# Second attention in pairs of key tiles, guard copy and output normalisation one query tile later, layer normalisations on ScalarE

## What was changed

On TensorE the second attention goes over key tiles two at a time: scores of both, both halves of the maximum scores, then values of both; the guard turn, the output turn and the slots come at the end of the pair that holds their tile. VectorE's guard copy moves from before the second pair of maxima to behind it, and the output normalisation from before the third pair to behind it. The eight normalising operations go from VectorE, (x - mean) * rstd, to ScalarE, x * rstd + shift, with shift = -mean * rstd made by two more small operations on GpSimd.

```diff
--- before.py
+++ after.py
@@ -305,7 +305,9 @@
         mv = sb("mv", [P, TT, 2])
         var = sb("var", [P, TT])
         rstd = sb("rstd", [P, TT])
+        shift = sb("shift", [P, TT])
         eps_t = sb("eps_t", [P, TT])
+        minus = sb("minus", [P, TT])
         power = sb("power", [P, TT])
 
 
@@ -358,7 +360,7 @@
         guard_in = [sem(f"guard_rows_loaded{i}") for i in range(RING)]
         guard_out = [sem(f"guard_rows_cleared{i}") for i in range(RING)]
         score_mm, exp_done, pv_mm, pv_ev = sem("scores"), sem("exponentials"), sem("values_added"), sem("values_copied")
-        att_out, p_var = sem("attention_stored"), sem("variance_eps")
+        att_out, p_var, p_inv = sem("attention_stored"), sem("variance_eps"), sem("inverse_deviation")
         x1_rdy, x1_out, xh_rdy = sem("x1_ready"), sem("x1_stored"), sem("x_hat_ready")
         sd_rdy, rt_rdy = sem("variance_ready"), sem("deviation_ready")
         y_rdy, y_out = sem("output_ready"), sem("output_stored")
@@ -728,7 +730,10 @@
                 pool.wait_ge(sd_rdy, no + 1)
                 pool.tensor_tensor(var[:, :], mv[:, :, 1], eps_t[:, :], ALU.add).then_inc(p_var, 1)
                 pool.wait_ge(p_var, no + 1)
-                pool.tensor_tensor(rstd[:, :], var[:, :], power[:, :], ALU.pow).then_inc(rt_rdy, 1)
+                pool.tensor_tensor(rstd[:, :], var[:, :], power[:, :], ALU.pow).then_inc(p_inv, 1)
+                pool.tensor_tensor(shift[:, :], mv[:, :, 0], minus[:, :], ALU.mult).then_inc(p_inv, 1)
+                pool.wait_ge(p_inv, no * 2 + 2)
+                pool.tensor_tensor(shift[:, :], shift[:, :], rstd[:, :], ALU.mult).then_inc(rt_rdy, 1)
 
             def body(seg):
                 if seg.name == "first":
@@ -794,7 +799,21 @@
             def halves(dst, i):
                 return dst[:, 512 * i:512 * i + 512]
 
+            def normalise(no, src, dst, rdy):
+
+                act.wait_ge(rt_rdy, no + 1)
+                for t in range(TT):
+                    ins = act.activation(dst[:, t, :], src[:, t, :], ACT.Identity, bias=shift[:, t:t + 1],
+                                         scale=rstd[:, t:t + 1])
+                ins.then_inc(rdy, 1)
+
             def step(seg, name, i):
+                if name == "norm2":
+                    normalise(norm_no(seg, 0), zt, x1, x1_rdy)
+                if name == "norm3":
+                    normalise(norm_no(seg, 1), x1, xh, xh_rdy)
+                if name == "norm5":
+                    normalise(norm_no(seg, 2), fin_in, y_sb, y_rdy)
                 if name == "spread":
 
                     if i == 0:
@@ -905,17 +924,18 @@
             dve.memset(ones_t[:, :], 1.0).then_inc(c_vec, 1)
             dve.memset(eps_t[:, :], EPS).then_inc(c_vec, 1)
             dve.memset(power[:, :], -0.5).then_inc(c_vec, 1)
+            dve.memset(minus[:, :], -1.0).then_inc(c_vec, 1)
             dve.wait_ge(c_pool, 8)
             dve.tensor_copy(ident_b[:, :], ident[:, :]).then_inc(c_vec, 1)
             dve.tensor_copy(iota_u[:, :], iota_i[:, :]).then_inc(c_vec, 1)
             dve.tensor_copy(iota_p[:, :], iota_pi[:, :]).then_inc(c_vec, 1)
             dve.tensor_scalar(lane[:, 1:2], lane[:, 0:1], 7, None, ALU.bitwise_and).then_inc(c_vec, 1)
-            dve.wait_ge(c_vec, 8)
+            dve.wait_ge(c_vec, 9)
             for r in range(ROUNDS - 1):
                 dve.tensor_scalar(digit[:, r:r + 1], lane[:, 1:2], SHIFTS[r], None, ALU.logical_shift_left).then_inc(c_vec, 1)
 
             dve.tensor_scalar(digit[:, ROUNDS - 1:], lane[:, 1:2], 1, None, ALU.min).then_inc(c_vec, 1)
-            dve.wait_ge(c_vec, 8 + ROUNDS)
+            dve.wait_ge(c_vec, 9 + ROUNDS)
             dve.nop().then_inc(c_rdy, 1)
             dve.memset(keys[ROWS:KP, :, :], 0.0).then_inc(c_pad, 1)
             dve.memset(queries[ROWS:KP, :, :], 0.0).then_inc(c_pad, 1)
@@ -1095,13 +1115,6 @@
                     ins = dve.bn_aggr(mv[:, t, :], stats[:, t, :])
                 ins.then_inc(sd_rdy, 1)
 
-            def normalise(no, src, dst, rdy):
-                dve.wait_ge(rt_rdy, no + 1)
-                for t in range(TT):
-                    ins = dve.tensor_scalar(dst[:, t, :], src[:, t, :], mv[:, t, 0:1], rstd[:, t:t + 1],
-                                            ALU.subtract, ALU.mult)
-                ins.then_inc(rdy, 1)
-
             def split_k2(seg):
 
                 dve.wait_ge(y_read, seg.y("k2", 1) + 1)
@@ -1119,18 +1132,11 @@
                     split_k2(seg)
                 elif name == "norm1":
                     statistics(seg, zt)
-                elif name == "norm2":
-
-                    normalise(norm_no(seg, 0), zt, x1, x1_rdy)
                 elif name == "stats2":
                     dve.wait_ge(x1_rdy, seg.other + 1)
                     statistics(seg, x1)
-                elif name == "norm3":
-                    normalise(norm_no(seg, 1), x1, xh, xh_rdy)
                 elif name == "norm4":
                     statistics(seg, fin_in)
-                elif name == "norm5":
-                    normalise(norm_no(seg, 2), fin_in, y_sb, y_rdy)
 
             def finish(seg, name, i):
                 t0 = 4 * i
@@ -1217,14 +1223,14 @@
                     if ahead:
                         maximum(seg, u + AHEAD, 0)
                     slot(seg, 2 * u)
+                    if ahead:
+                        maximum(seg, u + AHEAD, 1)
                     if seg.has(u + 1):
                         guard_copy(seg, u + 1)
                     if ahead:
-                        maximum(seg, u + AHEAD, 1)
+                        maximum(seg, u + AHEAD, 2)
                     if u > 0:
                         norm_outputs(seg, u - 1)
-                    if ahead:
-                        maximum(seg, u + AHEAD, 2)
                     slot(seg, 2 * u + 1, [lambda: maximum(seg, u + AHEAD, 3)] if ahead else [])
                 norm_outputs(seg, n - 1)
 
@@ -1493,17 +1499,20 @@
             def second_layer(seg):
                 n = L2.units
                 for u in range(n):
-                    for kt in range(TT):
-                        scores(seg, u, kt)
-                        values_behind(seg, u, kt)
+                    for k0 in range(0, TT, 2):
+                        pair = (k0, k0 + 1)
+                        for kt in pair:
+                            scores(seg, u, kt)
                         if seg.has(u + AHEAD):
-                            max_scores(seg, u + AHEAD, kt // 2, (kt % 2,))
-                        if kt == 3 and seg.has(u + 1):
+                            max_scores(seg, u + AHEAD, k0 // 2)
+                        for kt in pair:
+                            values_behind(seg, u, kt)
+                        if k0 == 2 and seg.has(u + 1):
                             turn_guard(seg, u + 1)
-                        if kt == 4 and u:
+                        if k0 == 4 and u:
                             turn_outputs(seg, u - 1)
                         for j, at in enumerate(seg.slot_kt):
-                            if kt == at:
+                            if at in pair:
                                 slot(seg, u * seg.slots + j)
                 values_behind(seg, n, 0)
                 values_behind(seg, n, 1)
```

## What the kernel has to compute

```python
# first attention: 16 heads of 8; only the 204 queries of largest norm in each head attend
top_idx = top_k(norm(Q, axis=2), 204)
out_sel = softmax(Q_sel @ K.T / sqrt(8)) @ V          # the other rows are zero
x1 = layernorm(x + scatter(out_sel) @ Wo.T + bo)
# second attention: 8 heads of 16, weights cut to m = 128 >> e rows for token segment e
xn = layernorm(x1) * norm_w + norm_b
q, k, v = per-segment projections of xn[..., :m]
attn_out = softmax(q @ k.T * 128 ** -0.5) @ v
y = per-segment attn_out[..., :m] @ o_w[:m, :m] + o_b, zero-padded, + x1
out = layernorm(x1 + y)
```

## The kernel as it stood

| what | before |
|---|---|
| median of 3 runs | 1301.12 us (1298.15 to 1304.15) |
| the profiled execution | 1300.3 us, span 1298.6 us, mean granted clock 0.872 |
| busy over the span | PE 1001.5, DVE 1002.3, ACT 658.7, POOL 366.4 us |
| 1100 to 1200 us (second attention): busy | PE 98.4, DVE 73.4, ACT 61.2, POOL 0.2 us, granted clock 1.00 |
| maximum scores' reduce (DVE), 700 to 1270 us | 495 operations, 681 ns mean, 320.6 us |
| wait of DVE for the turned guard rows, 700 to 1270 us | 71.8 us in 48 waits |
| chain of waits, whole span | PE 48%, DVE 31%, issue 11%, ACT 5% |
| one guard transfer in the chain of waits | issued at 1128.07 us, landed 1130.19 us |

### One profiled run, no edit

How to read it: one execution, slowest core, us unless ns; L and a number is a source line. 1 busy time by engine, 2 the same in 40 slices (tenths; PEclk the granted TensorE clock), 3 DMA queues, 4 the chain that set the end, 5 groups by cost and what they waited for, 6 DMA issues and landing times.

```text
span 1298.6 us, 29872 instructions
## 1 busy us (share of the span) xinstructions
PE 1001.5 (77%) x10052; PEld 451.6 (35%) x10052; DVE 1002.3 (77%) x2729; ACT 658.7 (51%) x1165; POOL 366.4 (28%) x342
## 2 busy tenths in 40 slices
PE   0417676576756767488788999989898998999995
PEld 0213334343433434244443333333232342333332
DVE  6487998579986799679976877769776787677872
ACT  0433435843366524755444566655465554566663
POOL 2525931349122671235600122001500015000000
PEclk9997868686778867689878999999898998999997
DMA  1111121130211212122232113131042110411110
GB/s 33 49 49 62 45 83 53 39 105 32 101 42 53 79 41 94 39 80 94 72 140 83 34 45 121 47 103 51 18 148 81 55 51 25 140 54 64 35 50 17
DMA packets 50721, 84.65 MB, mean 65 GB/s; under 512 B 8049, under 2 KB 21376, under 8 KB 50560
## 3 DMA queue, kind: packets, MB, share of 16 engines
q1 hardware_dynamic: 50560, 82.60, 19.3%
HBM read 42.76 MB, written 26.87 MB: 54 GB/s over the span
## 4 chain that ended last, share of the span: by engine, by line
PE 48%; DVE 31%; issue 11%; ACT 5%; DMA 2%; POOL 1%; SPq 1%; DVEq 0%; POOLq 0%; ACTq 0%
PE vbank L1351 14%; PE mbank L1321 13%; PE sbank L1339 9%; DVE mx_halves L1035 5%; ACT q_slots L805 3%; PE ybank L1260 3%; DVE max_sb L1031 3%; DVE sel_t L1020 3%; PE xbank L1284 3%; DVE sel L1011 2%; DVE cmp L963 1%; DVE fin_in L1101 1%; PE ybank L1427 1%; DVE stats L1091 1%; DVE found L975 1%
## 5 line engine op out<-in xcount | busy, mean ns | idle before, releaser
L770 ACT ACTIVATE probs<-sbank 128x512 f32<-128x512 f32 (+1 forms) x768 | 435.7, 570 | 369.5 <-PE sbank L1339 362.1
L1035 DVE TENSOR_REDUCE mx_halves<-mbank 128x1 f32<-128x512 f32 (+1 forms) x640 | 413.2, 681 | 66.8 <-PE mbank L1321 65.1
L1321 PE MATMUL mbank<-keys,queries 128*128 128x512 bf16 (+1 forms) x768 | 307.2, 428 | 45.5 <-DVE mx_halves L1035 42.0
L1351 PE MATMUL vbank<-probs,values 128*32 128x128 f32 (+1 forms) x6144 | 330.4, 290 | 8.2 <-ACT pv_sb L792 5.9
L1339 PE MATMUL sbank<-queries,keys 128*128 128x512 bf16 (+1 forms) x768 | 300.4, 392 | 46.1 <-ACT probs L770 28.7
L722 POOL TENSOR_SCALAR sel<-iota_u,pos_col 128x204 bf16<-128x204 bf16 x240 | 196.4, 836 | 275.3 <-DVE pos_col L1001 143.9
L1351 PEld LDWEIGHTS vbank<-probs,values 128*32 128x32 f32 x6144 | 126.5, 111 | 283.5 <-ACT probs L770 169.1
L729 POOL TENSOR_TENSOR var<-mv,eps_t 128x8 f32<-128x8 f32 x12 | 2.4, 201 | 533.5 <-DVE mv L1095 533.5
L1321 PEld LDWEIGHTS mbank<-keys,queries 128*128 128x128 bf16 (+1 forms) x768 | 76.2, 111 | 181.0 <-issue 100.8
L1031 DVE TENSOR_SCALAR_CACHE_REDUCE max_sb<-max_sb 102x512 bf16<-102x512 bf16 x128 | 82.7, 679 | 53.9 <-ACT max_sb L786 53.8
L1339 PEld LDWEIGHTS sbank<-queries,keys 128*128 128x128 bf16 x768 | 78.2, 102 | 85.2 <-ACT probs L770 35.8
(11 more groups left out here) (143 smaller groups left out, 948.2 us busy)
## 6 DMA issues: line engine op xcount, KB each, us to landing
pos_b<-positions SPq DMA_DIRECT2D x32, 408.0 KB
k_parts<-k_part SPq DMA_DIRECT2D x48, 256.0 KB, 2.9
keys<-k_parts SPq DMA_DIRECT2D x64, 192.0 KB, 2.6
values<-v_all SPq DMA_DIRECT2D x32, 256.0 KB, 2.8
q_parts<-q_part SPq DMA_DIRECT2D x24, 256.0 KB, 2.7
queries<-q_parts SPq DMA_DIRECT2D x32, 192.0 KB, 2.9
values<-v_all SPq DMA_DIRECT2D x32, 128.0 KB, 2.6
attention<-att SPq DMA_DIRECT2D x7, 512.0 KB, 3.4
```

The costliest lines, as they stand in the source:

```text
L770: act.activation(probs[:, kt % RING, 0:L.nq], sbank[kt % 2][:, 0:L.nq], ACT.Exp, scale=L.scale).then_inc(exp_done, 1)
L1035: dve.tensor_reduce(to, mbank[(2 * q + c) % M_BANKS][0:L.qw, :], AX_X, ALU.max).then_inc(max_red, 1)
L1321: pe.matmul(mbank[(2 * q + c) % M_BANKS][0:L.qw, :], queries[:, s, c0:c0 + L.qw], keys[:, s, c * 512:c * 512 + 512], start=True, stop=True ...
L1351: ins = pe.matmul(vbank[VW * g:VW * g + VW, 0:w], values[:, s, c:c + VW], probs[:, kt % RING, g * w:g * w + w], start=(kt == 0), stop=(kt ...
```

## Measured

The kernel now needs 3.0% less time.

| | before | after |
|---|---|---|
| median | 1300.19 us (1298.15 to 1304.15, 4 runs) | 1264.3 us (1260.89 to 1266.23, 4 runs) |
| ratio, with its 95% interval | 1 | 0.9701 [0.9672, 0.973] |
| span of the profiled execution | 1298.6 us | 1259.2 us |
| second attention: from the last turn of the first attention's outputs to the last turn of its own, on TensorE | 583.0 us | 542.9 us |
| a unit without a slot step, turn of the outputs to turn of the outputs | 7.64 us | 6.38 us |

A forecast was written before the change was run, and what follows sets the result against it. TensorE was taken to bound the second attention, busy 90 to 98% of nearly every stretch. Pairs gain 59 us, less 13 for guard rows and 6 for normalisations and coupling: 40 us, so 1,261 us, range 1,240 to 1,286.

The forecast's parts named there:

- The price of a step into the values, 0.23 us: TensorE, second attention: one excursion into the f32 values costs 0.23 us beyond its work; pairs spare one in two.
- The clean unit, 6.7 us: Second attention: a unit of one query tile and 8 key tiles falls from 7.63 to about 6.7 us.
- 6.5 us a unit: VectorE's need in the second attention: eight reduces at 0.65 to 0.68 us and the small operations.
- 59 us for TensorE's pairs: TensorE, second attention: 256 pairs of key tiles gain 0.23 us each at full clock, 59 us.
- Guard rows too late in each unit, 13 us: Later guard copy lets the next unit's first scores start at about 6.9 us, not 6.7; 64 x 0.2 = 13 us or more back.
- no gain, perhaps 3 us lost: Normalisations moved from VectorE to ScalarE: 5 to 6 us of stall a query batch on either engine, perhaps 3 us lost.
- The size of one operation: One normalising operation on ScalarE takes 0.27 us, estimated from a copy of the same size; eight make 2.2 us.
- The 6.2 us of one on VectorE: Time of one normalisation on VectorE, from one group that took 18.7 us for 24 operations.
- The sum: Whole kernel: 59 us for pairs, less 13 for guard rows, less 6 for normalisations and slot-step coupling, leaves 40 us gained.

## Review

### Why the prediction was right, and where only its sum was

The prediction said 1261 us, 1240 to 1286, and faster. The kernel takes 1264.3 us, ratio 0.9701 [0.9672, 0.973].

**Main cause.** TensorE passes between full-width and narrow matmuls half as often, and VectorE's operations stand in an order that lets it. The second attention fell from 583.0 to 542.9 us; a unit (one head and 512 queries) without a slot step (projections, normalisations and the like of neighbouring batches) fell from 7.64 to 6.38 us. Both halves are needed: with the pairs alone the kernel took 1296.53 us and such a unit still 7.63 us; VectorE's order added to that, and nothing else, gave 1268.07 us and 6.38 us. The whole change with key tiles one at a time took 1289.06 us and 7.36 us.

**The price of a step into the values, 0.23 us: right.** It was read as 0.31 + 0.36 - 0.22 - 0.22 us from the timeline. With all else changed, key tiles one at a time still take 0.89 us each, and two in a pair 1.55 us; 2 x 0.89 - 1.55 is 0.23 us. What the prediction left open is what makes it. With values and probabilities in bf16 the values still start 0.31 us after the scores, and in the kernel before the turn of the outputs, f32 like the values and over 128 columns like them but with full-width weights, starts 0.22 us after the maximum scores (1135.16 against 1134.94 us). So it goes with the width of the weights. The Trainium skill says in "TensorEngine Tiling (Array Packing)", under "Key Properties", that changing the tiling mode drains TensorE. The trace agrees as far as it goes: it shows the way in 0.09 us longer (0.31 against 0.22 us), and not a drain itself.

**The clean unit, 6.7 us: too long.** It is 6.38 us. The prediction counted the four spared steps (0.92 us) and not that the guard turn (the small transpose that brings the row maxima to the queries), narrow itself, moved from between full-width matmuls to behind the values, where the weights are narrow already. It went from 0.25 us to 0.03 us. That, a wait of 0.12 us ahead of a unit's first values that went down to 0.02 us, and 0.04 us more for the turn of the outputs (a transpose too) make the 0.28 us which the kernel with one key tile at a time still gains. The prediction also gave VectorE 6.5 us a unit; in such a unit of the kernel after (1190.58 to 1196.96 us) it is busy 5.99 us and TensorE all 6.38 us.

**The whole gain was put on TensorE: the step that failed.** The prediction took 59 us for TensorE's pairs and named VectorE's order only as a price, since the guard rows come later. With the pairs alone the gain was 0.4%, because VectorE stood 0.84 and 0.72 us a unit for the turns with reduces ready behind, and TensorE then stood 1.2 us a unit for empty banks. The order was a condition of the gain: 28 us with the pairs there. A sign of it was to be seen before, VectorE's 71.8 us of waits for the guard rows, 2.1 us after.

**Guard rows too late in each unit, 13 us: near in size, not in place.** A unit of 6.38 us has no such wait of TensorE's matmuls. Over the whole kernel the scores, matmul and weight load together and no time counted twice, waited 7.1 us for guard transfers in 5 places before and 16.0 us in 22 after, about 9 us more. More than half of it, 8.6 us, is six waits in units whose guard rows were issued 0.5 to 1.1 us after they were ready, behind the loads of a unit in the same queue.

**Normalisations, "no gain, perhaps 3 us lost": right alone, open in the whole.** The size of one operation was wrong, 0.27 us predicted and 0.48 us measured, so a normalisation keeps ScalarE busy 3.2 us (its eight operations overlap) and not 2.2; the copy it was read from takes neither scale nor bias from memory. The Trainium skill, "ScalarE: Activation LUTs", "What ACT_TABLE_LOAD costs", gives 186 ns + 0.833 ns an element, and about 93 ns more for each of scale and bias that comes from memory: an estimate of 479 ns for 128 elements with both. The measured 482 ns agrees. Moved alone, the normalisations made the kernel 0.34% slower [0.08%, 0.6%]. Within the change the one profile of each says 7 us faster, a fastest run against a slowest, while the intervals of the times overlap (1264.3 and 1268.07 us). The 6.2 us of one on VectorE was a mean of unlike ones: the output's normalisation took 8.3 us the first two times, while GpSimd split the next projections, and 2.1 us the third. With pairs and order, the two units around those first two took 27.9 and 27.3 us with the normalisations on VectorE, and 20.4 and 21.7 us with them on ScalarE; the whole second attention differs by only 7 us, so other units gave part of that back.

**The sum came out by two errors that cancel.** 1.26 us for 64 units would be 80 us, not 59. Of it 40 us and not 19 were given back: 26 units that took 7.6 to 7.75 us before gained 21.3 us where 1.26 us each would be 33, the other 38 only 18.9 us where it would be 48. That the total fell within 4 us of the forecast is luck in this part. In the unit where the value projections stand, both middle batches lost (10.87 to 17.73 us, 11.21 to 15.94 us). ScalarE there stands up to 5.8 us for a unit's loads (timeline of the kernel after):

```profile
934.78 0.60 ACT L863 ACTIVATE v_all<-ybank 128x512 f32<-128x512 f32 x1 [5.78 <-DMA queries<-q_parts]
```

Putting that step one slot later removed this wait and left the second attention at 542.6 us: the scores then stood 2.82 us for guard rows issued 3 us late behind the loads of a unit. The step was not what limited that unit alone; behind it stands the one queue with all of its transfers. In the whole change too the guard rows of that unit were issued 3.0 us after they were ready (928.18 us). That a second queue would give it back was not tried.

### What to carry to other kernels

Read the start-to-start distances of neighbouring matmuls by shape: where narrow and full-width weights alternate, group the narrow ones, and put other narrow matmuls (small turns) beside them. A producer that hands over twice as much half as often needs its consumer's small operations moved behind the batch, or the consumer waits for them with work ready and gives the gain back (here 1296.53 us without that, 1268.07 us with it). An engine freed by one part of a change shows the next shared thing, here a transfer queue served in order; look at what stands ahead of the urgent transfer before moving the step that waits.

### What the runs showed of the hardware

A passage from full-width into 32-column weights costs TensorE 0.09 us more than between full-width ones, with f32 and with bf16 alike, (0.31 against 0.22 us from start to start), and an 8-column turn costs 0.25 us in all between full-width matmuls and 0.03 us directly behind the values.

The clock fell behind an idle stretch. TensorE stood 3.42 us in 928 to 936 us, and in the 8 us behind it the granted clock was 0.53, nearly all at the 1.2 GHz level (half of 2.4 GHz). In the kernel after (stretch; length; busy of PE, PEld, DVE, ACT, POOL; granted clock; DMA share, GB/s):

```profile
928.00:936.00 8.00, 4.58 (x50) 2.44 (x48) 3.56 (x11) 2.22 (x5) 0.00 (x0) 1.00 0.82 278
936.00:944.00 8.00, 7.90 (x51) 4.07 (x52) 2.58 (x4) 3.45 (x7) 0.00 (x0) 0.53 0.22 83
```

A pair of score matmuls takes 1.10 us there at 935.93 us against 0.60 us at the full clock, so this wait cost more than its own length. The kernel before has such a place as well: TensorE was busy 1.67 of the 6 us from 919 us on, and the granted clock was 0.50 in the 6 us behind.

A 4-element operation of VectorE can take as long as a large one beside GpSimd. While GpSimd split the keys, this one took 2.30 us, against 0.17 us in 80 of its 96 executions (kernel after, timeline):

```profile
916.85 2.36 POOL L693 TENSOR_TENSOR k_part<-rest,ones_t 128x1024 bf16<-128x1024 f32 x1
916.93 2.30 DVE L1068 TENSOR_SCALAR g_part<-mx 128x4 bf16<-128x4 f32 x1
```

It ended within 0.02 us of GpSimd's operation. The output's normalisations on VectorE show the same, with the case without GpSimd beside it (kernel before, timelines of VectorE and GpSimd, 914 to 925 us and 1213 to 1217 us):

```profile
914.88 8.28 DVE L1101 TENSOR_SCALAR fin_in<-fin_in,mv,rstd 128x128 f32<-128x128 f32 x8
916.06 2.40 POOL L687 TENSOR_TENSOR q_part<-q,ones_t 128x1024 bf16<-128x1024 f32 x1 [5.98 <-ACT q L837]
918.53 2.12 POOL L689 TENSOR_TENSOR rest<-q,q_part 128x1024 f32<-128x1024 f32 x1
920.73 2.34 POOL L691 TENSOR_TENSOR q_part<-rest,ones_t 128x1024 bf16<-128x1024 f32 x1
...
1214.15 2.13 DVE L1101 TENSOR_SCALAR fin_in<-fin_in,mv,rstd 128x128 f32<-128x128 f32 x8
```

Of the first eight operations the five that start before GpSimd's take 0.34 us each and the last three 2.39, 2.27 and 2.49 us. The second eight, with GpSimd idle, take 0.34 us each. TensorE stood up to 5.0 us for what VectorE did behind the first eight. No run moved GpSimd's work away.
